# W1's gradient of three blocks taken from the normalised input and multiplied with Wk, in place of transposed keys

### What does this kernel compute?

```python
x = layernorm(x)
keys = x @ Wk + bk
values = x @ Wv + bv
alr = MAX_ALR * sigmoid(x @ Wlr + blr)
# two residual layers: h = h + silu(h @ W + b), for (W1, b1) and (W2, b2), from h = keys
loss = sum(mean((pred(keys) - values) ** 2, axis=-1) * alr)
g = grad(loss)                      # for W1: keys^T @ dz1, over all 2048 tokens
W = W * (1 - LR * WD) - LR * g / (sqrt(g * g) + EPS)
retrieved = pred_with_new_W(x @ Wq + bq)
```

### Which lines change?

The keys are a product of the normalised input, so keys^T dz1 = Wk^T (xn^T dz1) + bk (sum of dz1)^T. For blocks 0 to 2 the gradient's left factor is now `xn_tok`, which is token-major from the start, gathered in bank 4, columns 0 to 127; the transposes and copies of those blocks' keys are gone. After block 2 ScalarE copies the sum out (`gx`), TensorE multiplies it with Wk into columns 128 to 255 and adds the bias part, made of a matrix with bk on its rows (`bk_rows`) and a diagonal matrix of the summed dz1 (`slope_diag`). Block 3 still uses transposed keys and adds to the same columns.

```diff
+            pool.memset(ones[:], 1.0).then_inc(ones_ready, 1)
...
-        WAVE = ["dh1", "dz2", "z2", "h1", "n2", "z1", "alr", "gw2", "dz1", "v", "gw1", "k", "n1", "kp", "x", "fw"]
+        WAVE = ["dh1", "dz2", "z2", "h1", "n2", "z1", "alr", "gw2", "dz1", "v", "gw1", "n1", "kp", "x", "fw"]
...
             if w == NB:
-                yield from (("dh1", last), ("dz2", last), ("q", 0), ("dz1", last), ("gw2", last),
+                yield from (("dh1", last), ("dz2", last), ("gx", 0), ("q", 0), ("gk", 0), ("dz1", last), ("gw2", last),
                             ("gw1", last), ("b2", 0), ("q", 1), ("q", 2), ("q", 3))
...
 # TensorE, dh1_product
                 if b:
                     pe.wait_ge(dh1_done, b)
+                else:
+                    pe.wait_ge(bk_rows_ready, 1)
...
+            def gradient1(b):
+                pe.wait_ge(tr_out, turn("dz1", b) + 1)
+                if b < NB - 1:
+                    for t in tiles(b):
+                        last = mm(bank[4][:, 0:P], xn_tok[:, t, :], dz1_tok[:, t, :], start=(t == 0),
+                                  stop=(t == T - TB - 1))
+                    if b == NB - 2:
+                        last.then_inc(gx_mm, 1)
+                else:
                     pe.wait_ge(last_k_out, 1)
+                    for t in tiles(b):
+                        last = mm(bank[4][:, P:2 * P], k_tok[:, t, :], dz1_tok[:, t, :], start=False,
+                                  stop=(t == T - 1))
+                    last.then_inc(gw1_mm, 1)
+
+            def key_rows():
+                pe.wait_ge(ones_ready, 1)
+                pe.wait_ge(bk_diag_ready, 1)
+                mm(bank[6][:, 0:P], ones[:], bk_diag[:]).then_inc(bk_mm, 1)
+
+            def gradient1_from_x(_):
+                pe.wait_ge(gx_ready, 1)
+                mm(bank[4][:, P:2 * P], wk_sb, gx[:], start=True, stop=False)
+                pe.wait_ge(slope_diag_ready, 1)
+                mm(bank[4][:, P:2 * P], bk_rows[:], slope_diag[:], start=False, stop=False)
...
             feature_major_x(1)
+            key_rows()
             k_product(1)
...
-                "k": lambda b: token_major("k", kT, b, kT_ready),
...
 # ScalarE
+            def key_bias_diag():
+                act.wait_ge(ident_ready, 1)
+                act.activation(bk_diag[:], ident[:], ACT.Identity, scale=col(BK)).then_inc(bk_diag_ready, 1)
+
+            def key_rows_out():
+                act.wait_ge(bk_mm, 1)
+                copy(bk_rows[:], bank[6][:, 0:P], bk_rows_ready)
+
+            def gradient_x_out(_):
+                act.wait_ge(slope_ready, 1)
+                act.activation(slope_diag[:], ident[:], ACT.Identity,
+                               scale=slope_sum[:, 0:1]).then_inc(slope_diag_ready, 1)
+                act.wait_ge(gx_mm, 1)
+                copy(gx[:], bank[4][:, 0:P], gx_ready)
...
             act.wait_ge(early_in, 16)
+            key_bias_diag()
             kT_out(0)
             sig1_out(0)
             xnT_out(1)
             nsig1_out(0)
+            key_rows_out()
             kT_out(1)
...
 # VectorE
                 if w == NB - 1:
                     layer1_slope(w)
+                    dve.wait_ge(dz1_done, NB - 1)
+                    dve.tensor_reduce(slope_sum[:], gb[:, 0:1, 0:NB - 1], AX_X, ALU.add).then_inc(slope_ready, 1)
...
-            run(adam(w1n[:], w1_sb, bank[4][:, 0:P], adam_tmp[:, 2, :], adam_tmp[:, 3, :], w1n_ready))
+            run(adam(w1n[:], w1_sb, bank[4][:, P:2 * P], adam_tmp[:, 2, :], adam_tmp[:, 3, :], w1n_ready))
```

More of the change, by code:

```diff
@@ L133, in memory_and_experts @@
         w1n, w2n = sb("w1n", [P, P]), sb("w2n", [P, P])
+        ones = sb("ones", [P, P])
+        bk_diag = sb("bk_diag", [P, P])
+        bk_rows = sb("bk_rows", [P, P])
+        gx = sb("gx", [P, P])
+        slope_sum = sb("slope_sum", [P, 1])
+        slope_diag = sb("slope_diag", [P, P])
         adam_tmp = sb("adam_tmp", [P, 4, P])
@@ L194, in memory_and_experts @@
             "shift_ready", "centred", "lg_read", "dp_done"))
+        ones_ready, bk_diag_ready, bk_mm, bk_rows_ready = (sem(n) for n in (
+            "ones_ready", "bk_diag_ready", "bk_mm", "bk_rows_ready"))
+        gx_mm, gx_ready, slope_ready, slope_diag_ready = (sem(n) for n in (
+            "gx_mm", "gx_ready", "slope_ready", "slope_diag_ready"))
         last_k_tr, last_k_out = sem("last_k_tr"), sem("last_k_out")
@@ L200, in memory_and_experts @@
             "h_mm", "g_done", "y_mm", "b2_mm", "init_done", "acc_done", "yn_done", "mean_ready", "y_centred"))
-        WAVE = ["dh1", "dz2", "z2", "h1", "n2", "z1", "alr", "gw2", "dz1", "v", "gw1", "k", "n1", "kp", "x", "fw"]
+        WAVE = ["dh1", "dz2", "z2", "h1", "n2", "z1", "alr", "gw2", "dz1", "v", "gw1", "n1", "kp", "x", "fw"]
         LAG = {"dh1": -1, "dz2": -1, "z2": 0, "h1": 0, "n2": 0, "z1": 1, "alr": 0, "gw2": -1, "dz1": -1,
-               "v": 1, "gw1": -1, "k": 0, "n1": 1, "kp": 2, "x": 3, "fw": 1}
+               "v": 1, "gw1": -1, "n1": 1, "kp": 2, "x": 3, "fw": 1}
         def wave(w):
@@ L231, in memory_and_experts @@
         for w in range(NB + 1):
-            TURNS += [step for step in wave(w) if step[0] in ("x", "k", "h1", "dz2", "dz1")]
+            TURNS += [step for step in wave(w) if step[0] in ("x", "h1", "dz2", "dz1")]
         PARTS = [(TB * b, TB) for b in range(NB - 1)] + [(T - TB, TB // 2), (T - TB // 2, TB // 2)]
@@ L470, in last_keys, with gradient2 @@
                 last.then_inc(last_k_tr, 1)
-            def gradient(into, left, right, b, kind, done):
-                pe.wait_ge(tr_out, turn(kind, b) + 1)
-                if (kind, b) == ("dz1", NB - 1):
-                    pe.wait_ge(last_k_out, 1)
[L476 to L479, removed]
+            def gradient2(b):
+                pe.wait_ge(tr_out, turn("dz2", b) + 1)
+                for t in tiles(b):
+                    last = mm(bank[0][:, 0:P], h1_tok[:, t, :], dz2_tok[:, t, :], start=(t == 0), stop=(t == T - 1))
+                if b == NB - 1:
+                    last.then_inc(gw2_mm, 1)
+            def gradient1(b):
[7 more added lines that the diff above has]
+                else:
+                    pe.wait_ge(last_k_out, 1)
+                    for t in tiles(b):
+                        last = mm(bank[4][:, P:2 * P], k_tok[:, t, :], dz1_tok[:, t, :], start=False,
[10 more added lines that the diff above has]
+                mm(bank[4][:, P:2 * P], bk_rows[:], slope_diag[:], start=False, stop=False)
             def keep_clock(scratch, count):
@@ L506, in _ @@
                 "last_k": last_keys,
-                "gw2": lambda b: gradient(bank[0][:, 0:P], h1_tok, dz2_tok, b, "dz2", gw2_mm),
-                "gw1": lambda b: gradient(bank[4][:, 0:P], k_tok, dz1_tok, b, "dz1", gw1_mm),
+                "gw2": gradient2, "gw1": gradient1, "gk": gradient1_from_x,
             }
@@ L810, in _ @@
                 "n1": nsig1_out, "n2": nsig2_out, "fw": fw1_high,
-                "last_k": last_keys_out, "b2": b2_rounded,
-                "k": lambda b: transposed("k", b, tok(k_tok, b)),
+                "last_k": last_keys_out, "gx": gradient_x_out, "b2": b2_rounded,
                 "h1": lambda b: transposed("h1", b, tok(h1_tok, b)),
```

### What does the profiler show before the change?

The page is one execution under the profiler, slowest core; times in us unless marked ns, Lnnn a source line. Parts: engine busy times, 40 slices in busy tenths (PEclk is TensorE's granted clock), DMA queues, the critical chain, the costliest instruction groups (busy, mean ns, idle before and its releaser), DMA issues.

```text
span 178.8 us, 3146 instructions
## 1 busy us (share of the span) xinstructions
PE 168.5 (94%) x1044; PEld 137.1 (77%) x1044; DVE 139.1 (78%) x545; ACT 96.7 (54%) x170; POOL 25.3 (14%) x35
## 2 busy tenths in 40 slices
PE   6888999999999999999999999999999999999970
PEld 6534466667747488989889999989989998999960
DVE  2899995989798888898476699586799775548683
ACT  3158776759553695538357356535336735435511
POOL 2460000000003352040000224000115000002011
PEclk9999999999999999999999999999999999999997
DMA  4993000000000000000000000100000100000101
GB/s 105 302 337 93 6 0 4 0 0 2 4 0 0 0 2 0 4 0 0 4 0 2 0 4 0 59 0 4 2 0 0 64 0 0 0 4 2 59 0 59
DMA packets 3567, 4.99 MB, mean 28 GB/s; under 512 B 352, under 2 KB 2016, under 8 KB 3552
## 3 DMA queue, kind: packets, MB, share of 16 engines
q1 hardware_dynamic: 3552, 4.81, 8.6%
HBM read 3.76 MB, written 1.05 MB: 27 GB/s over the span
## 4 chain that ended last, share of the span: by engine, by line
PE 84%; DVE 10%; ACT 2%; DMA 1%; issue 1%; POOL 0%; DVEq 0%; ACTq 0%
PE bank L383 77%; PE bank L391 4%; DVE stats L949 2%; DVE xnT L1250 2%; DVE xn_tok L962 2%; DMA x_tok<-in_x_dram 1%; DVE mv L952 1%; PE bank L583 1%; PE bank L570 1%; ACT L883 1%; DVE vpe L957 0%; POOL rstd L343 0%; DVE sig L1047 0%; DVE vT L1044 0%; DVE h1T L991 0%
## 5 line engine op out<-in xcount | busy, mean ns | idle before, releaser
L1238 DVE SCALAR_TENSOR_TENSOR xnT<-bank,w_tok,xnT 128x128 f32<-128x128 f32 x112 | 31.5, 344 | 20.9 <-PE bank L383 20.3
L343 POOL TENSOR_TENSOR rstd<-vpe,minus_half 128x4 f32<-128x4 f32 (+1 forms) x25 | 23.7, 952 | 149.7 <-DVE vpe L957 135.4
L383 PE MATMUL bank<-z_hi,fW_hi 128*128 128x512 f32 (+1 forms) x67 | 28.6, 430 | 0.1
L383 PE MATMUL bank<-z_hi,fW_lo 128*128 128x512 f32 (+1 forms) x67 | 25.4, 381 | 0.0
L383 PE MATMUL bank<-z_lo,fW_hi 128*128 128x512 f32 (+1 forms) x67 | 24.9, 384 | 0.0
L383 PEld LDWEIGHTS bank<-fW_sb,sig 128*128 128x128 f32 x192 | 23.1, 192 | 0.8
L383 PE MATMUL bank<-fW_sb,sig 128*128 128x128 f32 x192 | 23.4, 275 | 0.0
L883 ACT ACTIVATE sig<-bank,early_sb 128x512 f32<-128x512 f32 x24 | 15.8, 685 | 9.6 <-PE bank L383 9.6
L383 PEld LDWEIGHTS bank<-fW_sb,h1T 128*128 128x128 f32 x160 | 19.3, 192 | 1.1 <-issue 0.4
L383 PEld LDWEIGHTS bank<-fW_sb,k_tok 128*128 128x128 f32 x160 | 19.5, 192 | 0.8
L883 ACT ACTIVATE k_tok<-bank,early_sb 128x512 f32<-128x512 f32 x20 | 13.5, 687 | 11.6 <-PE bank L383 11.6
(11 more groups left out here) (146 smaller groups left out, 270.6 us busy)
## 6 DMA issues: line engine op xcount, KB each, us to landing
fW_raw<-in_fW_dram SPq DMA_DIRECT2D x1, 1024.0 KB, 9.5
x_tok<-in_x_dram SPq DMA_DIRECT2D x3, 256.0 KB, 4.7
out_dram<-xn_tok SPq DMA_DIRECT2D x3, 256.0 KB, 2.5
early_sb<-in_early_dram SPq DMA_DIRECT2D x1, 268.0 KB, 3.6
late_sb<-in_late_dram SPq DMA_DIRECT2D x1, 264.0 KB, 5.2
x_tok<-in_x_dram SPq DMA_DIRECT2D x2, 128.0 KB, 2.6
b_raw<-in_late_dram SPq DMA_DIRECT2D x16, 4.0 KB
out_dram<-xn_tok SPq DMA_DIRECT2D x2, 128.0 KB, 1.9
```

The costliest lines, as they stand in the source:

```text
L343: pool.tensor_tensor(rstd[:, ln, where], vpe[:, ln, where], minus_half[:, 0:where.stop - where.start], ALU.pow).then_inc(rstd_ready[ln], 1)
L383: return pe.matmul(out_, lhsT, rhs, start=start, stop=stop)
L1238: last = dve.scalar_tensor_tensor(out=y_tok[:, t, :], in0=bank[Y_BANK[m % len(Y_BANK)]][:, i * P:(i + 1) * P], scalar=w_tok[:, t, e:e + 1] ...
```

### How fast was the old version?

| what | value |
|---|---|
| median of 3 runs | 180.55 us |
| the profiled execution: its own time | 180.56 us |
| its span in the trace | 178.8 us |
| PE busy | 168.5 us (94%) |
| PEld busy | 137.1 us (77%) |
| DVE busy | 139.1 us (78%) |
| ACT busy | 96.7 us (54%) |
| POOL busy | 25.3 us (14%) |
| share of PE in the chain that ended last | 84% |
| granted TensorE clock, mean | 0.993 |

### Did it help?

The kernel needs nearly the same time, 0.37% less.

The kernel after takes 179.92 us (median of 6 runs, 179.78 to 180.12), the kernel before in the same comparison 180.58 us (6 runs). The ratio is 0.9963, 95% interval 0.9953 to 0.9973: faster by about 0.37%, clear of the noise. The profiled execution took 179.80 us (before 180.56 us), a difference of 0.76 us.

A forecast was written before the change was run, and what follows sets the result against it. TensorE and VectorE were taken to pace each other in the gradient stage, VectorE stopping only for dh1. 1.4 us gained before the last block less 0.4 lost at the end gave 1.0 us: 179.5 us, range 178.7 to 180.5.

The forecast's parts named there:

- a gain of over 0.5%: Whole kernel: faster by over 0.5%, chance 0.56; within 0.5% had 0.33, slower 0.11.
- VectorE stops only for dh1, and what shortens TensorE's queue ahead of dh1 is worth time: Gradient stage: VectorE waits 1.72 us for dh1 of block 1, 0.62 for block 2; shortening TensorE's queue saves up to 2.34.
- Blocks 0 and 1 bring dh1 of block 1 forward by 0.8 to 0.9 us, block 2 adds 0.5 us, together about 1.4 us: Gradient stage before the last block: removed key transposes and bank 7 evictions bring dh1 sooner, about 1.4 us together.
- The pieces that the prediction names: Ahead of dh1: one key transpose set each 0.44 us, plus about 0.3 us from bank 7 freed at block 0.
- the 0.3 us at block 0: Block 0's key set holds bank 7 ahead of block 3's x transposes, delaying dz2 transposes; undoing this gives about 0.3 us.
- The additions at the start and the slope reduction cost nothing: Ones matrix, key bias rows and two small ScalarE passes fall early where ScalarE waits; slope reduction fits a VectorE wait.
- The completion at the end loses about 0.4 us: Last block: TensorE's matmuls wait for gx ahead of the dz1 transposes, ending near 46.95 instead of 46.55: about 0.4 us lost.
- The way named for a slower end, VectorE holding the pace: Gradient stage: VectorE sets the pace, waits shrink little, the late 0.4 us remains: 180.95 us; slower had chance 0.11.

### Why was the prediction right in its direction and a third too large?

The main cause of the measured outcome: without the key transposes TensorE reaches dh1 of blocks 1 and 2 sooner, so that VectorE stands 0.75, 1.19 and 1.30 us earlier at its dh1 steps of blocks 1, 2 and 3; the completion with Wk ahead of the last dz1 transposes hands 0.56 us of the 1.30 us back. By the completion are meant ScalarE's two passes for gx and slope_diag and TensorE's two matmuls that use them. The rest, 0.74 us in the trace, is the gain: 0.76 us between the two profiled executions (180.56 and 179.80 us) and 0.66 us between the medians (180.58 and 179.92 us). The prediction was 179.5 us, in a range of 178.7 to 180.5 that holds the measured time; it took a gain of over 0.5% for likeliest, and the gain is 0.37%.

- *VectorE stops only for dh1, and what shortens TensorE's queue ahead of dh1 is worth time.* Right in the main, and shown. With TensorE's transposes put back alone, into a bank that nobody reads, the kernel took 181.33 us against 180.74 before (27 runs beside it); in its trace the dh1 step of block 3 came 1.06 us later than after the change, and the waits were 1.66 and 0.63 us again (1.72 and 0.62 before, 1.04 and 0.19 after). With ScalarE's copies put back alone it took 180.08 us, and nothing moved by more than 0.01 us between the h1 step of block 1 and the new weights. The other 0.24 us of the 1.30 us is what is left after the transposes: the turns in bank 7, in which TensorE waited for ScalarE's key evictions. At block 2 the trace shows one: before, the dz2 transposes start 0.14 us after the key eviction has ended (38.05 and 38.19 us) and 0.95 us after the start of dh1; after, 0.86 us. The amount comes by subtraction, since no run put the turns back alone.
- *Blocks 0 and 1 bring dh1 of block 1 forward by 0.8 to 0.9 us, block 2 adds 0.5 us, together about 1.4 us.* Measured 0.75 us, then 0.44 us more, 1.19 us in all at the dh1 step of block 2. The pieces that the prediction names come to the same, 0.44 + 0.3 us for blocks 0 and 1 and 0.44 us for block 2, about 1.2 us; it gave no reason for the larger figures. Of the 0.3 us at block 0 it laid all on bank 7; by the run with the transposes put back, which took back 0.62 us at dh1 of block 1, the transposes' own time at block 0 is 0.62 - 0.44 = 0.18 us, and 0.13 us is left for the bank's turn. A last 0.11 us came at block 3, which had not been counted: VectorE's second-layer step of that block starts 0.79 us after the step ahead of it before (39.65 and 40.44 us) and 0.67 us after the change (38.47 and 39.14 us), as it waits for ScalarE's sigmoid (done at 40.40 us before), this for TensorE's product, and this stands behind the dz2 transposes that waited for bank 7. The term came out at 1.30 us in place of 1.4; that it is so near is in part luck, as the uncounted 0.11 us fills half of what had been put on top of the pieces.
- *The additions at the start and the slope reduction cost nothing.* Right: VectorE's h1 step of block 1 is at 20.48 us in both traces, and its wait for the last dh1 shrank from 0.61 to 0.55 us with the 0.15 us reduction ahead of it.
- *The completion at the end loses about 0.4 us.* Right in mechanism, and too small: the path from dh1 of block 3 to W1's new weights grew from 5.98 to 6.54 us, by 0.56. With gx made earlier, where ScalarE stands idle, the growth was 0.15 us (the kernel took 179.53 us), and without the completion 0.01 us (179.52 us). The step that failed is the size of this term. From the end of the dz2 eviction to the dz1 transposes behind the completion the prediction counted 0.85 us (46.1 to 46.95); the trace after has 1.05 us (44.81 to 45.86). ScalarE's two passes took 0.45 us in place of 0.4, TensorE started 0.05 us after them, and the two matmuls took 0.55 us. The same two matmuls took 0.45 us (44.19 to 44.64) in the kernel where gx was ready before TensorE came to them. There the weight load of the first began 0.10 us ahead of it (44.09 and 44.19 us), and its pair of passes took 0.39 us; where TensorE waited for gx, load and matmul began together (45.31 us), and the pair took 0.49 us. Of the 0.20 us more about 0.05 us comes back, as the dz1 transposes no longer start from a wait (0.60 us in place of 0.66).

The time of such a small matmul fits a page of the Trainium skill. The trace of the kernel with gx made earlier shows each fp32 matmul as two records, about 0.22 us for 128 columns (44.42 to 44.64 us), while four transposes of 128 columns take 0.44 us (45.50 to 45.94 us), half as much each. The Trainium skill, page "FP8 and Floating Point Precision", section "TensorE Precision Notes", gives true FP32 as four passes through the array. An estimate from that page, with 128 columns at the 2.4 GHz level, is 4 x 128 / 2.4 GHz = 0.21 us; the trace agrees, at a mean granted clock of 0.998 in that execution.

So the sum was 1.4 - 0.4 = 1.0 us where the trace has 1.30 - 0.56 = 0.74 us. The way named for a slower end, VectorE holding the pace, did not occur: the two waits shrank by 0.68 and 0.43 us.

### What carries over to other kernels?

Where two engines pace each other, look for the waits of the one on the other: the transposes ahead of such a wait were worth 1.06 us of the about 1.3 us that they take, and the copies on the third engine, although they take 0.6 us a block, were worth nothing. This rewriting takes work from the middle of a pipeline and adds a completion at its end, and there nothing else hid the completion; place its pieces in waits of their engines as soon as their inputs are there. Here that alone was worth 0.41 us of the 0.56 us lost.

### What did the runs show of the hardware that was not expected?

The start of an execution can shift the whole kernel: in the profiled execution of the kernel with ScalarE's copies put back, ScalarE's first keys began at 10.23 us in place of 8.79 us, and VectorE was 0.75 us later at the h1 step of block 1, about as much as the whole change is worth. In that execution the first weights took 4.1 us from issue to landing, against 3.7 us in the kernel after, but another with 4.2 us was only 0.19 us later at that step. What sets it apart is TensorE: the four passes of its first key and value products took 3.14 us (from 8.14 us), and 1.95 or 1.96 us in the other five traces, although the granted clock of that stretch reads 1.00 here as in the kernel after. Why the passes were slow stays open. Differences of this size are better read between two fixed steps of each trace than from one time.
